# The 64-key state in 64x64 tiles, with its bias as a tensor of its own

## The diff under test

Two neighbouring heads now lie above each other in the 128 partitions, 64 keys each. The state of one half of the heads is two pieces (one per batch) of 128x256, in banks 0 and 1, and the matmuls that read or update it are 64x64 tiles: four positions, by head parity r and batch c. The two parities of a prediction go to two different banks, so a prediction takes two banks of the ring; the ring has banks 3 to 7. The transposed keys and queries are copied whole, as they come, instead of head by head.

The bias has left the state and lies in bank 2, on rows 32i to 32i+5. Each update adds to it by eight matmuls with 32 output rows. After the state copy ScalarE makes an f32 and a bf16 copy of it, GpSimd splits it into exact bf16 parts in three steps, and each prediction adds it by eight bf16 64x64 matmuls with a 0/1 matrix. The predictions of the first chunk of each pair read the first state without a copy. At the start of each pair ScalarE writes the state into PSUM; one matmul per bank ahead of the first pair sets the banks up. All order strings and the bank string are new (their text is left out here).

```diff
-    "PE": ("11001101101000111001101100101010011011100010010p0rks0lkqasl0b1qa010dkklbea1d1leabk1q0bdlfkefla0dqkqea10bolkff1bdoqaekl"
+    "PE": ("11000011011110010101101100011010000111101010001p0rkkllaaqq1b00kk100sbsdp1lle1deaabqqbkk10dllffdaeq0b10eako11bqffd0kloe"
...
+            def begin_two(name):
+                low, high = (int(BANKS[ring[0] + n]) for n in range(2))
+                ring[0] += 2
+                assert low < high
+                emptied(low)
+                emptied(high)
...
-            def predict(b, src, f):
-                for h in range(HH * f, HH * (f + 1)):
-                    for c in range(2):
-                        last = mm(bank[b][64 * c:64 * c + 64, (h % HH) * HD:(h % HH + 1) * HD],
-                                  src[:, h, 64 * c:64 * c + 64], w_sb[:, f, c, h % HH, :], start=True, stop=True)
-                end(last, b)
+            def predict(into, src, f, state, bias, wait_bias):
+                for g in range(4):
+                    n = slice(g * HD, (g + 1) * HD)
+                    for r in range(2):
+                        rows_r = slice(64 * r, 64 * r + 64)
+                        for c in range(2):
+                            mm(bank[into[r]][64 * c:64 * c + 64, n], src[rows_r, f, g * 128 + 64 * c:g * 128 + 64 * c + 64], state(rows_r, c)[:, n],
+                               start=(g == 0), stop=False, skip_group_check=True)
+                wait_bias()
+                for s in range(2):
+                    for r in range(2):
+                        rows_r = slice(64 * r, 64 * r + 64)
+                        for c in range(2):
+                            last = mm(bank[into[r]][64 * c:64 * c + 64, 0:PB].rearrange("p (k s d) -> p k s d", k=2, s=2)[:, :, s, :],
+                                      pick_bf[rows_r, 2 * c + s:2 * c + s + 1].broadcast_to([64, 64]),
+                                      bias[rows_r, f, :].rearrange("p (k d) -> p k d", k=2), start=False, stop=(s == 1), skip_group_check=True)
+                end(last, into[1])
...
                 elif what == "d":
+                    pe.wait_ge(S["w_ready"], (SLOTS + 2) * p + s + 2)
+                    if s:
+                        pe.wait_ge(S["bias_copied"], g)
...
-                    for h in range(HH):
-                        for c in range(2):
-                            last = mm(bank[2 * f + c][0:C, h * HD:(h + 1) * HD], k_sc[64 * c:64 * c + 64, HH * f + h, :],
-                                      grad[64 * c:64 * c + 64, h, :], start=False, stop=(h == HH - 1), skip_group_check=True)
+                    for n in range(4):
+                        for r in range(2):
+                            for c in range(2):
+                                h, rows_c = 2 * n + r, slice(64 * c, 64 * c + 64)
+                                last = mm(bank[c][64 * r:64 * r + 64, PB * f + n * HD:PB * f + (n + 1) * HD],
+                                          k_sc[rows_c, HALF * f + h * HD:HALF * f + (h + 1) * HD],
+                                          grad[rows_c, h, :], start=False, stop=(n == 3), skip_group_check=True)
+                    for k in range(2):
+                        for i in range(4):
+                            h, at = 2 * (2 * k + i % 2) + i // 2, PB // 2 * f + k * HD
+                            last = mm(bank[2][32 * i:32 * i + 32, at:at + HD], scales[:, HH * f + h, :], grad[:, h, :],
+                                      start=False, stop=(k == 1), skip_group_check=True)
...
             def state(f):
-                nc.scalar.copy(w_sb[:, f, :, :, :].rearrange("p b h d -> p (b h d)"),
-                               ps[0:C, 2 * f:2 * f + 2, :].rearrange("p a c -> p (a c)")).then_inc(S["w_ready"], 1)
-            def split_heads(key, dst, f):
-                src = filled(act, key).rearrange("p (g t) -> p g t", g=4)
-                d = dst[0:HD, HH * f:HH * (f + 1), :].rearrange("p (g e) t -> p g e t", e=2)
-                nc.scalar.copy(d[:, :, 0, :], src[0:HD])
-                nc.scalar.copy(d[:, :, 1, :], src[HD:128]).then_inc(drained(key), 1)
+                nc.scalar.copy(w_sb[:, f, :, :], ps[:, 0:2, PB * f:PB * (f + 1)]).then_inc(S["w_ready"], 1)
+                nc.scalar.copy(bias32[:, f, :], bias_cols(f))
+                nc.scalar.activation(lead[:, f, :], bias_cols(f), ACT.Identity, scale=residue1[:, :]).then_inc(S["bias_copied"], 1)
+            def turned(key, dst, f):
+                src = filled(act, key)
+                nc.scalar.copy(dst[:, f, :], src).then_inc(drained(key), 1)
...
+            def split_bias(p, s):
+                p, s, j, f, g, hs, cols = slot_of(p, s)
+                pool.wait_ge(S["bias_copied"], g + 1)
+                P.tensor_tensor(residue[:, f, :], bias32[:, f, :], lead[:, f, :], ALU.subtract).then_inc(S["bias_step"], 1)
+                pool.wait_ge(S["bias_step"], 2 * g + 1)
+                P.tensor_scalar(second[:, f, :], residue[:, f, :], residue2[:, :], None, ALU.mult).then_inc(S["bias_step"], 1)
+                pool.wait_ge(S["bias_step"], 2 * g + 2)
+                P.tensor_tensor(parts[:, f, :], residue[:, f, :], second[:, f, :], ALU.subtract).then_inc(S["bias_ready"], 1)
```

More of the change, by code:

```diff
@@ L29 @@
 HALF = HH * HD
-C = HD + 1
+PB = 4 * HD
+REP = 6
 EPS_K, LN_EPS, TTT_EPS = 1e-4, 1e-5, 1e-6
@@ L64, in shape_constants @@
     head_of_feat = np.arange(FEAT) // M
+    bias_row = np.arange(128) % 32
     same = (head_of_dim[:, None] == head_of_feat[None, :]).astype(np.float32)
@@ L72, in shape_constants @@
         "token_rate": np.tile(1.0 / np.arange(1, K + 1, dtype=np.float32), 2)[:, None].astype(np.float32),
+        "residue1": ((bias_row < REP) & (bias_row % 3 >= 1)).astype(np.float32)[:, None],
+        "residue2": ((bias_row < REP) & (bias_row % 3 >= 2)).astype(np.float32)[:, None],
+        "twin_mask": (np.arange(128)[:, None] // K == np.arange(REP)[None, :] // 3).astype(np.float32),
+        "pick": ((bias_row < REP)[:, None] & ((bias_row // 3)[:, None] == np.arange(4)[None, :] // 2)
+                 & ((np.arange(128) // 32 % 2)[:, None] == np.arange(4)[None, :] % 2)).astype(np.float32),
     }
@@ L96 @@
[L96 to L109, removed]
@@ L121 @@
-PER_TOKEN = {"v": SLOTS, "z": SLOTS, "w": SLOTS, "y": SLOTS, "0": N_STEPS, "1": N_STEPS, "r": 1, "p": 1, "s": 2, "k": SLOTS, "l": SLOTS, "a": SLOTS, "b": SLOTS, "c": SLOTS, "d": SLOTS,
+    "PE": ("11000011011110010101101100011010000111101010001p0rkkllaaqq1b00kk100sbsdp1lle1deaabqqbkk10dllffdaeq0b10eako11bqffd0kloe"
+           "sads1b1kle11adb1qqlkba0dl010ffeedab0okkffq0sllqeda1k0sb1aeolb0d0a0kkqqlffb0med1eadqq0kl0oba10b0fmedf10lq1eadom1b0q1fe0"
+           "d1femo1mffrkolkalabb0qqk100dk1ll1aed1eakqbbm10lmdffkeald1qmbea1o1bdqkkqll0fae001d1bfma1okb1dq1le0adqk1lbfe0bpkad0f0lof"
+           "0eqk0aedqq1lb1f0mkoead0bl0feadqkqflkeq0bo0ka01bffl0md0eadqolbea11q10mb1d1fed10femmo11fmrkklflaaqssbb1k0o0d00dmlq1ae1kk"
+           "ebbll1ammd0fqqeqak1l1dk0bfleaqo0b1fdk1e1almbdf1ak1debolqq00ad1bfe10kfeqlkad00b10qofklf0aedoblk01aedlm0ba0kqlkfqedbq1fe"
+           "admlo00fe0qbqk0a0b1lfdm1ba101e1d1ofed0q1femmrmkkqlqamobfflkaoldbakmmbkedlaedbkqqlfpladbeamfebqqkdlkofedalabbfekkofdqlq"
+           "aedmlqabkkbfeodlqfaedbflkolamedabqqmbffkkdlleaedbkqolaqdfemabfmebqqdodfefeoffmmommmm"),
@@ new lines @@
+    "ACT": ("001001100111110011100001111100010110101010001100k0klrla1vavqq000kkpps1sd1lledeavawwvqqkk110dllffdeqav11eawwvok0qff0d1o"
+           "le1advk1kle1a1dv00qklwaqvw0dl10ffeeaww10dvkffokqll0qea1vd0k1aelvw0wod0av0kqqklffe0dmaevqq001dkloaw0v1w0efd1flmq0e1avw1"
+           "wod0q1desswffe1wmm1ffrk1ool0kavlav0qkq0dk1llm1a1evm0dewaqvpwk10mdlffkeadvlqweav1o1d1kklqqlfae0wd11vfmma111vow0m0kqdela"
+           "dwvk0lqfe0w1akv000flfdeqkowea0qqv11fdk0leaovdw0wleafdqv0kqflkew0wqo0avkf10f0mld0ae1dqvloe1a1qv1wdmw01edmfw0fe1wm1fkrkl"
+           "0la1fovaqvss1k000odlq11daevmmkkell1awmvd0wqqfeqakv0d1kllfe10waqv1do1fkwe1almvmd1afkwved10qql1waovde00kfe1lkaqv00wfwqd1"
+           "fflkoav00eld0ok1waedlv0avkqf0wlqeqdkwefa0d1lmmvwp0oe0qqk0a1v0flfdm1awv11e0w1df1ed0qw1femmrwkqlkasvoofflksqaolvdmmavked"
+           "klmavewwdkqqllavdfeavmmewkflwdqqkfedalowvavfeokkfdqlqaevdwlwaqvkfekdlqofawvdefklmloawvdmeawvqmqffkkdlleavewwdkqolavqde"
+           "affvmmwdeqqwodfeefwwoffommmmmm"),
@@ new lines @@
+    "DVE": ("11000011110011001011011100110000111001100001110001r0aza1zbc00bc1e1aezayyzbcbc01a01ze0ebayycz1b1caez1bc111az1bcaze00yyb"
+           "c1eeayy000z1bc0aze0bca0ey0zbycazm00b01ec1aez10bamyy0zcb1ce0001ayzemm1bc1ey1eyy1m1r010azmabzcb00caez11eaymzbycbc1aze1yb"
+           "acz110b0ec0011aym1mezbacz1bc1e000yayz1bceyaz110b0cey0eaz0bcmazmyebc00eyaz0e0bcyyaz001b1ca1zembca1z0eb1y0cmye0m11e1yym0"
+           "r10a1zazbcbc001maez1mbcyaez1byca1z0110ebcyaez0bm1caymzeb0ca111zbeycya00z1b1ec1e0az0yy0bc0az0b0cee1yazmmbac0z0ebyc1yea0"
+           "zy100beazmc1bc1a10z0ye1ymmbc101eermyyazbcazmmabzcbcaezeyybcazmaezmbcbeyyceazayzbcbceaezmyabyzcbceayzebcamyzemaybzcbcae"
+           "zeyybcazmmeabzcbcyeyeeyymmmmmm"),
```

(144 more changed lines are left out.)

43 lines of the change are left out of this document (14 added, 29 removed).

## What the kernel has to compute

```python
def step(carry, inp):                       # one chunk of 64 tokens, per batch and head
    W, bb = carry
    xq_c, xk_c, xv_c = inp
    ...
    Z1 = xk_c @ W + bb                      # "z": prediction from the keys
    ...                                     # x_hat, grad_x: normalized rows, gradient
    dW = einsum('bhkc,bhkd->bhcd', eta * xk_c, grad_x)
    db = (eta * grad_x).sum(-2, keepdims=True)
    Wn, bn = (W - dW, bb - db)
    Zq = xq_c @ Wn + bn                     # "zq": prediction from the queries
    ...
    out = xq_c + g * ((Zq - mu2) / std2) + be
    return ((Wn, bn), out)
```

## Where the time went without the edit

| What | Value |
| --- | --- |
| time, median of three | 988.7 us |
| span of the profiled execution (its own time is this span) | 985.0 us |
| VectorE, ScalarE, GpSimd busy | 783.2, 659.2, 332.6 us |
| TensorE: prediction from the queries (L532), 2048 instructions | 72.6 us |
| ScalarE: state copy (L786), 66 times | 1.008 us each |
| ScalarE: copy of one half of the transposed keys (L793), 64 times | 0.579 us each |
| GpSimd: product of keys and scales (L1361), 64 times | 1.091 us each |

### Its profile

One profiled execution on the slowest core, in us unless ns is written; L12 is line 12 of the kernel. 1 busy time (PEld: TensorE's weight loads), 2 busy tenths in 40 slices (PEclk: granted clock), 3 DMA queues, 4 the chain that ended last, 5 costly groups with the idle time before them and its releaser, 6 DMA issues.

```text
span 985.0 us, 27065 instructions
## 1 busy us (share of the span) xinstructions
PE 930.1 (94%) x10918; PEld 708.3 (72%) x10918; DVE 783.2 (80%) x1956; ACT 659.2 (67%) x1247; POOL 332.6 (34%) x434
## 2 busy tenths in 40 slices
PE   6689999999999989899999999999999999999997
PEld 5466566686787776677778776687878766777784
DVE  4845449887978778997889869997888966888884
ACT  3463355799666576698766576699765565787764
POOL 1970002133341421224342322233442332446542
PEclk9689979999999999999999999999999997999999
DMA  9000010000000010000000010000000000000000
GB/s 337 11 2 1 1 43 2 2 2 1 3 1 3 12 44 1 2 2 1 3 13 2 12 34 12 1 3 2 3 12 2 5 19 12 2 3 13 2 2 21
DMA packets 15863, 16.03 MB, mean 16 GB/s; under 512 B 2045, under 2 KB 14333, under 8 KB 15357
## 3 DMA queue, kind: packets, MB, share of 16 engines
q1 hardware_dynamic: 15741, 14.31, 4.7%
HBM read 10.12 MB, written 2.10 MB: 12 GB/s over the span
## 4 chain that ended last, share of the span: by engine, by line
PE 78%; DVE 9%; ACT 8%; issue 2%; DMA 1%; POOL 1%; SPq 0%; POOLq 0%; DVEq 0%; ACTq 0%
PE ps L532 12%; PE ps L593 6%; PE ps L599 6%; PE ps L525 5%; PE ps L587 5%; PE ps L576 5%; PE ps L617 5%; PE ps L507 3%; PE ps L514 3%; PE ps L481 3%; PE ps L472 3%; PE ps L504 2%; PE ps L434 2%; PE ps L398 2%; PE ps L586 1%
## 5 line engine op out<-in xcount | busy, mean ns | idle before, releaser
L1358 POOL TENSOR_TENSOR gbase<-zhat,gamma 128x512 f32<-128x512 f32 x64 | 81.6, 1275 | 320.0 <-DVE scl L1125 312.6
L1366 POOL TENSOR_TENSOR zq_sqq<-zq_sqq,qinv 128x512 f32<-128x512 f32 x64 | 67.9, 1062 | 253.8 <-DVE qinv L1149 253.8
L593 PEld LDWEIGHTS ps<-grad,k_sc 64*65 64x65 f32 x2048 | 67.4, 138 | 22.6 <-issue 19.6
L786 ACT COPY w_sb<-ps 65x1024 f32<-65x1024 f32 x66 | 66.5, 1007 | 23.6 <-PE ps L593 20.0
L532 PEld LDWEIGHTS ps<-w_sb,keys 65*64 65x64 f32 x2048 | 66.2, 139 | 21.3 <-issue 13.0
L532 PE MATMUL ps<-w_sb,keys 65*64 65x64 f32 x2048 | 73.7, 225 | 6.0 <-ACT keys L794 4.4
L593 PE MATMUL ps<-grad,k_sc 64*65 64x64 f32 x2048 | 75.6, 224 | 1.4 <-DVE grad L1143 1.4
L532 PEld LDWEIGHTS ps<-w_sb,queries 65*64 65x64 f32 x2048 | 65.1, 138 | 16.0 <-issue 7.7
L532 PE MATMUL ps<-w_sb,queries 65*64 65x64 f32 x2048 | 72.6, 224 | 3.4 <-DVE feats L1015 1.2
L599 PEld LDWEIGHTS ps<-h,pack_ttt 128*128 128x128 f32 x512 | 64.2, 195 | 12.1 <-issue 6.4
L576 PE MATMUL ps<-pack_ttt,h 128*128 128x512 f32 x128 | 71.0, 642 | 1.9 <-DVE feats L1015 1.3
(11 more groups left out here) (252 smaller groups left out, 2339.3 us busy)
## 6 DMA issues: line engine op xcount, KB each, us to landing
x<-in_x SPq DMA_DIRECT2D x8, 256.0 KB, 3.3
xc<-x SPq DMA_DIRECT2D x16, 128.0 KB, 2.4
out_x<-xc SPq DMA_DIRECT2D x14, 128.0 KB, 2.4
pack_ttt<-in_ttt SPq DMA_DIRECT2D x1, 1216.0 KB
keys<-in_gam_bet_rows SPq DMA_DIRECT2D x1, 1024.0 KB
w_sb<-in_compose SPq DMA_DIRECT2D x1, 1024.0 KB, 9.0
zq_sqq<-in_wmod SPq DMA_DIRECT2D x1, 768.0 KB, 4.7
pack_expert<-in_expert SPq DMA_DIRECT2D x1, 680.0 KB, 15.8
```

The source lines that it names most:

```text
L593: last = mm(bank[2 * f + c][0:C, h * HD:(h + 1) * HD], k_sc[64 * c:64 * c + 64, HH * f + h, :], grad[64 * c:64 * c + 64, h, :], start=Fals ...
L786: nc.scalar.copy(w_sb[:, f, :, :, :].rearrange("p b h d -> p (b h d)"), ps[0:C, 2 * f:2 * f + 2, :].rearrange("p a c -> p (a c)")).then_in ...
L1358: P.tensor_tensor(gbase[:, cols], zhat[:, cols], gamma2[:, cols], ALU.mult).then_inc(S["g_hat"], 1)
L1366: P.tensor_tensor(heads(zq_hat[:, cols]), heads(zq_hat[:, cols]), per_head(qinv[:, hs]), ALU.mult).then_inc(S["zq_ready"], 1)
```

## Forecast, written ahead of the run

TensorE was taken as the bound: 86 us saved less about 50 us for the bias leaves 36 us, of which 30 were counted after waiting, from 988.7 to 959 us; 8 in 10 between 925 and 1003.

## On the chip

Slower: a run takes 2.9% more time than it did.

The changed kernel takes 1014.7 us (median of four, 1013.6 to 1016.3) against 986.8 us of the kernel before (four runs): a ratio of 1.029, 95% interval 1.026 to 1.032. It is 28 us slower. The forecast was 959 us, 30 us less than the 988.7 us it started from. The profiled execution has a span of 1011.8 us.

A forecast was written before the change was run, and what follows sets the result against it.

The forecast's parts named there:

- TensorE bounds the kernel: Whole kernel: TensorE was taken as the bound, busy 94% of the span and holding 78% of the chain that ended last.
- An instruction of a prediction or update falls from 36 to about 22 ns, 86 us saved: TensorE's state updates and predictions: four 64x64 tiles side by side cut each of 6144 instructions, saving 86 us.
- The rival, that an instruction has a floor of 33 to 36 ns whatever the tiling: TensorE: issue cost stays, nothing saved, 2048 more instructions add 70 us, ending near 1050 us; slower had chance 0.19.
- its softer form of 30 ns: TensorE: each instruction takes 30 ns, so the kernel ends near 1000 us; no chance of its own given.
- the floor of 25 to 28 ns that went into the 22: TensorE instruction time: the expected 22 ns was set halfway between a perfect halving and this floor.
- The bias adds 50 us of TensorE, which leaves 36 us less: TensorE: 1024 bf16 instructions in predictions and 1024 in updates, with tiling changes, cost about 50 us; net 36 us less.
- VectorE is unchanged, so only part of the gain comes back as waiting: VectorE, busy 96.7 of 110 us in the last stage, returns part of the gain as waiting; 30 us counted.
- The copies and GpSimd steps for the bias are hidden behind the other half's work: Between update and bias product: two small copies and three small GpSimd steps were taken as hidden, no time counted.

## Looking back

### Why the prediction was wrong

The kernel took 1014.7 us where it had taken 986.8 us, and 959 us was forecast. The main cause is that in the changed kernel's schedule GpSimd's products and VectorE's operations on SBUF fall together and hold each other up. VectorE, busy 839.2 us where it was 783.2 us for the same 1956 instructions, now leads the chain that ended last. With GpSimd's three large products per slot and its three steps that split the bias all replaced by fills, which read nothing, the changed kernel took 955.0 us; with the three steps alone replaced it took 1003.4 us. The products replaced in the kernel before moved it from 985.0 to 983.0 us only, which is within the noise. In the two kernels with fills VectorE is busy alike, 766.7 us in the changed one and 765.7 us in the one before.

Two other readings of the 48.4 us between 1003.4 and 955.0 are bounded. The fills are somewhat shorter than undisturbed products, 0.35 us per slot; 64 slots of it are 22 us even if every bit of it lay on the chain, an estimate that leaves at least 26 us. The granted clock rose from 0.961 to 0.972, which by TensorE's 893.6 us is worth 10 us at most by the same kind of estimate. New orders that cost time by their waits alone do not fit either, as the orders are the same in both kernels.

- *TensorE bounds the kernel.* Right for the kernel before: 17.5 us taken off its VectorE gave 2 us. It stopped being so with the change: the chain went from 78% TensorE to 41% VectorE and 29% TensorE.
- *An instruction of a prediction or update falls from 36 to about 22 ns, 86 us saved.* Right in mechanism and near in size: 22.4 ns, and by the rows 138.1 us where it was 221.9 us. Over the whole engine, with all work on the bias left out, it was 73.9 us. The rival, that an instruction has a floor of 33 to 36 ns whatever the tiling, is refuted, and so is its softer form of 30 ns; the floor of 25 to 28 ns that went into the 22 does not show either, as 22.4 lies below it. By the prediction's own terms these two come to about 1059 and 1012 us, not 1050 and 1000; the second is near the measured time, but by another way than the one that the runs show. The Trainium skill, "TensorEngine Tiling (Array Packing)", section "Tiling Modes", has independent tiles load weights and multiply in parallel; the trace agrees, at 22.4 ns of engine time with four tiles of 64x64 against 36.9 ns with two. That is 0.61 of it and not a half.
- *The bias adds 50 us of TensorE, which leaves 36 us less.* Mis-sized, and the net was luck. The rows of the bias hold 68.6 us (37.9 + 2.4 + 28.3), but part of it overlaps other matmuls: with all work on the bias left out TensorE is busy 856.2 us, with it 891.4 us, so it adds 35.2 us. The saving was 73.9 where 86 was counted, the bias 35.2 where 50 was counted, and the two misses cancel to 38.7 us.
- *VectorE is unchanged, so only part of the gain comes back as waiting.* This is the step that failed. Its instructions are unchanged, its time is not: 783.2 to 839.2 us. In the kernel before 50 of the 256 large operations with two SBUF inputs overlapped a GpSimd instruction, in the changed one 147, and their time beyond the undisturbed 0.68 or 0.69 us of each grew from 8.5 to 33.7 us. VectorE had been read as a fixed load that a faster TensorE would lean on; it was a load whose length depends on where GpSimd's work falls, and that place moved.
- *The copies and GpSimd steps for the bias are hidden behind the other half's work.* Wrong too. With the three GpSimd steps left out the kernel took 1003.5 us, 11 us less; with the steps done and not awaited it took 1006.6 us, 8 us less. That is no price for a wait as such: with three fills awaited in their place, 1.70 us per slot where the steps took 2.01 us, it took 1003.4 us. Whether the shorter wait or the missing reads saved the 11 us there is not shown. With all work on the bias left out it took 986.8 us, 17 us less again.

So leaving out the work on the bias undoes the 28 us as well, and the loss can't be shared out in one way only. But that run also shows the main cause at work: the stacked state alone saved 73.9 us of TensorE's busy time and not one microsecond of the kernel's, with VectorE busy 831.1 us and holding 50% of the chain.

With fills in both kernels the change gains 28 us, 955.0 against 983.0 us, close to the 30 us of the forecast. TensorE's saving was there and could be had. How close the two numbers lie is partly luck: the fills are a little shorter than the work they stand for, and TensorE was busy 49.0 us less in that pair, not 36.

The Trainium skill, "SBUF — State Buffer", section "Who interferes with whom", states that a VectorE instruction with two SBUF inputs contends with a GpSimd instruction that reads SBUF and not with one that only writes it. The traces agree: the 147 overlaps with reading instructions in the changed kernel cost 33.7 us, the 92 overlaps with fills alone in the kernel with fills 0.1 us, and the operation with a PSUM input kept its 692 ns. The Trainium skill, "SBUF — State Buffer", section "Who interferes with whom", also calls the port pair that the two engines share an exclusive lock. One piece of the timeline agrees: a VectorE operation of 0.68 us, recorded as starting while GpSimd's product ran, took 1.52 us and ended 0.54 us after the product, so it could hardly have done much before the product's end. The product itself took 1.60 us in place of 1.04; it had begun together with another VectorE operation, which kept its 0.68 us.

What stays open: whether it is the new orders themselves or what the stacked state makes possible that puts GpSimd's products there. No run has the old orders under the new state, where each prediction takes two banks of a ring of five and not one of a ring of four. Of VectorE's 56 us, the four large groups hold 25.2 us and three groups of small operations 22.2 us (hat<-xc,mv,inv grew from 343 to 588 ns, y<-y,mv,gg from 348 to 628, tiles<-y,mv,inv from 390 to 560, 32 times each); the rest lies in many groups and was not followed.

### What to carry to other kernels

Before a schedule is redone, find VectorE's instructions with two SBUF inputs and its scalings of one SBUF input, and see in the timeline which of them GpSimd's reading instructions meet: a balanced kernel can hide tens of microseconds there that no instruction count shows. When the bound engine is made 4% lighter, the next engine's busy time must be taken as elastic, not as the number on the old page. To find such a loss, replace the suspect's instructions with fills of equal length in both kernels, and compare the lengths afterwards: the one that gains is the one that was paying, up to what the fills were shorter by.

### What the runs showed of the hardware

- 64x64 tiles in fours took 22.4 ns of TensorE per f32 instruction of 64 columns, against 36.9 ns with two tiles side by side; the length of one, about 225 ns, stayed the same.
- A bf16 instruction of 64x64 over 128 columns took 39 ns (37.9 us by 960), more than the 22 ns of an f32 one over 64 columns. Type and columns both differ, and no run separates them.
- Three fills of 128x512 on GpSimd took 0.53 us each and, being awaited by the predictions, cost the kernel no more than no step at all (1003.4 against 1003.5 us); three reading steps on 128x128, of 0.53 to 0.75 us each, cost 11 us.
- A VectorE scaling with one SBUF tensor and two values per partition (hat<-xc,mv,inv, 128x128) took 0.34 us alone and 0.87 us beside reading GpSimd instructions in the changed kernel. In the kernel with fills it took 0.49 us beside fills alone (20 times), where the operation with two SBUF tensors (y<-y,mv,gg) took 0.345 us (19 times), as long as alone. So fills did not leave every operation of VectorE untouched.
